# Attention kernel on one core: order tables searched anew, and one product of a constant ahead of each distance's first product and of each group of scores

**Profiler page.** The page is one execution under the profiler, slowest core; times in us unless marked ns, Lnnn a source line. Parts: engine busy times, 40 slices in busy tenths (PEclk is TensorE's granted clock), DMA queues, the critical chain, the costliest instruction groups (busy, mean ns, idle before and its releaser), DMA issues. The chain is left out here.

```text
span 2186.3 us, 43929 instructions
## 1 busy us (share of the span) xinstructions
PE 1970.1 (90%) x16511; PEld 1324.2 (61%) x16519; DVE 1592.8 (73%) x3657; ACT 861.1 (39%) x1686; POOL 762.9 (35%) x823
## 2 busy tenths in 40 slices
PE   4798998898898899899889889999799999799996
PEld 2474564565466456456446545876799999444544
DVE  6969759948947965984894895471366765899996
ACT  2022233234234123322413413323166665598894
POOL 2523512541551451363255155132266655100000
PEclk7898999999899989999989998999899999899998
DMA  3000000000000000000000000003622222301000
GB/s 116 11 1 16 1 3 16 2 21 16 1 21 9 9 16 8 16 7 17 16 1 22 17 1 21 8 6 133 251 71 72 72 71 62 95 20 44 7 9 20
DMA packets 70177, 72.46 MB, mean 33 GB/s; under 512 B 12976, under 2 KB 58592, under 8 KB 69840
## 3 DMA queue, kind: packets, MB, share of 16 engines
q1 hardware_dynamic: 61296, 51.75, 7.9%
q0 software_dynamic: 8672, 17.91, 2.3%
HBM read 38.05 MB, written 27.43 MB: 30 GB/s over the span
## 5 line engine op out<-in xcount | busy, mean ns | idle before, releaser
L669 ACT ACTIVATE a_prep<-ps 128x1536 f32<-128x1536 f32 (+1 forms) x112 | 155.7, 1390 | 329.0 <-PE ps L1304 215.9
L1839 ACT ACTIVATE b_hid<-ps,b_stage 128x128 f32<-128x128 f32 x572 | 163.6, 368 | 138.4 <-PE ps L1954 138.4
L897 DVE TENSOR_REDUCE a_mpart<-ps 128x4 f32<-128x512 f32 (+1 forms) x320 | 190.0, 655 | 32.1 <-PE ps L1245 22.4
L1824 POOL DMA_INDIRECT rows_y<-b_orow,b_target x143 | 164.3, 1149 | 119.2 <-DVE b_orow L1929 116.4
L482 POOL TENSOR_TENSOR a_X<-a_X,a_txy 128x480 f32<-128x480 f32 (+14 forms) x240 | 180.8, 771 | 59.9 <-DVE a_txy L847 58.6
L476 POOL TENSOR_TENSOR a_K<-a_K,a_yU 128x480 f32<-128x480 f32 (+14 forms) x120 | 83.7, 698 | 314.0 <-DVE a_yU L842 312.9
L1117 PE MATMUL ps<-a_txy,cst 128*128 128x480 f32 (+14 forms) x480 | 177.1, 475 | 13.2 <-DVE a_txy L829 12.3
L1954 PE MATMUL ps<-b_hTp,b_stage 128*128 128x128 f32 x1144 | 152.5, 277 | 0.0
L1963 PE MATMUL ps<-b_stage,b_hid 128*128 128x128 f32 x1144 | 151.2, 275 | 0.3 <-ACT b_hid L1839 0.3
L864 DVE TENSOR_TENSOR a_mats<-ps,cst 128x512 f32<-128x512 f32 x112 | 69.9, 684 | 108.5 <-PE ps L1146 108.5
L1954 PEld LDWEIGHTS ps<-b_hTp,b_stage 128*128 128x128 f32 x1144 | 140.5, 194 | 0.0
(11 more groups left out here) (462 smaller groups left out, 4343.5 us busy)
## 6 DMA issues: line engine op xcount, KB each, us to landing
b_hrow<-rows_h SPq DMA_DIRECT2D x143, 65.0 KB, 1.9
b_w<-in_wexp SPq DMA_DIRECT2D x16, 514.0 KB, 10.0
d_got<-rows_y SPq DMA_DIRECT2D x32, 256.0 KB, 3.9
rows_h<-a_txy SPq DMA_DIRECT2D x19, 325.0 KB, 3.2
rows_y<-b_orow,b_target POOLq DMA_INDIRECT x143, 2.4
out<-xs SPq DMA_DIRECT2D x8, 256.0 KB, 2.3
cst<-in_const SPq DMA_DIRECT2D x1, 1865.5 KB, 14.6
rows_h<-a_mats,r_slot POOLq DMA_INDIRECT x112
```

The costliest lines, as they stand in the source:

```text
L669: nc.scalar.activation(Pt[:, at:at + width, :], ps[:, 4:4 + width, :], ACT.Exp).then_inc(e_exp.sem, width)
L897: nc.vector.tensor_reduce(mpart[:, i, j, 4 * g:4 * g + 4], ps[:, 4 + n % 4, :].rearrange("p (r j) -> p r j", r=4)[:, :, 0:128 if i != j el ...
L1824: nc.gpsimd.indirect_dma_start(yrows, bass.IndirectOffsetOnAxis(target[:, p % DEEP:p % DEEP + 1], 0), orow[:, p % DEEP, :], None).then_inc ...
L1839: last = nc.scalar.activation(hid[:, p % 2, f, :], ps[:, p % 2, 128 * f:128 * f + 128], ACT.Gelu, bias=stage[:, p % 3, AT_B1 + f:AT_B1 + f ...
```

**Old kernel.**

- time, median of 3 runs: 2192.63 us
- profiled execution, its own time: 2188.12 us
- span of the profile: 2186.3 us
- mean granted TensorE clock: 0.938
- TensorE matmul busy: 1970.1 us (90%), 16511 instructions
- TensorE weight load busy (overlaps): 1324.2 us (61%)
- VectorE busy: 1592.8 us (73%)
- ScalarE busy: 861.1 us (39%)
- GpSimd busy: 762.9 us (35%)

**Task.**

```python
w = w * jax.lax.rsqrt(jnp.sum(jnp.square(w), -1, keepdims=True) + EPS_NORM)
beta = 2.0 * jax.nn.sigmoid(x @ beta_w)
g = jax.nn.log_sigmoid(x @ g_w + g_b)
...
C = jnp.einsum('bhtd,bhsd->bhts', w, w) * beta[:, :, None, :]
L = jnp.where(tri_s, C, 0.0) + jnp.eye(T, dtype=x.dtype)
Rhs = jnp.where(tri_s, jnp.einsum('bhtd,bhjd->bhtj', w, k), 0.0)
A = jax.scipy.linalg.solve_triangular(L, Rhs, lower=True, unit_diagonal=True)
qw = jnp.where(tri, jnp.einsum('bhid,bhtd->bhit', q, w), 0.0)
S = jnp.einsum('bhid,bhjd->bhij', q, k) - jnp.einsum('bhit,bhtj->bhij', qw, beta[..., None] * A)
G = jnp.cumsum(g, axis=-1)
logits = S * scale + (G[..., :, None] - G[..., None, :])
logits = jnp.where(tri, logits, -1e+30)
P = jax.nn.softmax(logits, axis=-1)
o = jnp.einsum('bhij,bhjd->bhid', P, v)
```

**Modification.** All order tables get new strings (the `pe` and `ve` strings of `ORDER`, which are not used as such, go). Two products are added to TensorE's stream. Each multiplies the bf16 identity by a broadcast of itself (128x512) into a bank that the next product of the stream overwrites with `start=True`; nobody reads it. One stands ahead of the first product of each distance from 2 to 15, in the 7 fronts that overlap a back, as a step of its own in the tables: 14 in each. It waits until the bank has been read (`e_yU(d - 2)`), but not for `tU`. The other stands ahead of the first product of each group of scores, behind the same wait as that product: 14 in each of 8 backs.

```diff
@@ -1100,6 +1093,12 @@
                         ("X", 10, 0): V.turned(), ("X", 11, 1): V.part()} if routing else {("U", 4): V.begun()}
                 for d in range(1, C):
                     n = NC * (C - d)
+                    if over_back and d >= 2:
+                        yield
+                        pe.wait_ge(*e_yU(d - 2))
+                        if ("U", d) in held:
+                            pe.wait_ge(*held["U", d])
+                        mm(ps[:, 0, :], identb[:, :], ident4b, start=True, stop=True, skip_group_check=True)
                     yield
                     pe.wait_ge(*e_tU(d - 1))
                     if d >= 2:
@@ -1291,6 +1290,8 @@
                             pe.wait_ge(*e_exp(GROUPS[k - 1][-1]))
                         elif lane == 0:
                             pe.wait_ge(*e_mulv())
+                        if lane == 0:
+                            mm(ps[:, 4, :], identb[:, :], ident4b, start=True, stop=True, skip_group_check=True)
                         some = slice(32 * g, 32 * g + (32 if i == j else 24))
                         mm(ps[:, 4 + lane, :].rearrange("p (r i) -> p r i", r=4), aux_l[some, 128 * j:128 * j + 128],
                            aux_m[some, :, 128 * i:128 * i + 128], start=True, stop=False, skip_group_check=True)
```

The tables, cut to the first string of one of them (the others change in the same way; the letters `f` grow by the 14 new steps in the two tables of TensorE for overlapping stages):

```diff
 ORDER_BEGIN = {
-    'pe': ('bbbbbbbbbfbbbbfbfbfbbbfffbbbbbbbbbbfbbbbbfffbbbbbbbbffbbbfbbbfbbbbfffbbbbbbffbbbbbffbbbbbrbbbbbfbbbb'
...
+    'pe': ('bbbbbbbbbfbbbfbfbffbbbbbbffbbbbbbbfbbbbbbfbbffbbbbbbbfbfbfbbbfbbfbbffbbbbbfbffbbbbfbbbbbfbrbbbbbffbb'
...
 ORDER_ROUTE = {
...
 ORDER_END = {
...
```

More of the change, by code:

```diff
@@ L149 @@
 ORDER = {
[L150 to L157, removed]
+    'act': ('bffbbfbbfffbfffbfbbffbbffffffbbbbbbbbbbbbbbbbbbbbbbbbbbffbbbb'),
+    'po': ('bbbbbbbfffffffffffffffbfffbfbbfbfbbfffffbffffffbffffffffffffffff'),
 }
@@ L170 @@
-    'act': ('bbffbbfbbfffbfbfffffbbbffbfffbfbbbbbbbbbbbbbbbbbbbbbbbfbfbbbb'),
-    'po': ('bbbbbbbfffffffffffffffbfffbfbbbfbbfbbfffffffffffffffffffffffffff'),
+    'pe': ('bbbbbbbbbfbbbfbfbffbbbbbbffbbbbbbbfbbbbbbfbbffbbbbbbbfbfbfbbbfbbfbbffbbbbbfbffbbbbfbbbbbfbrbbbbbffbb'
+           'bbbbffbbbbbbfbbbfffffbfbbbbbffbfbfbbfbbfbbbbbfbfbbbfbbbbffffbbfbbbbfffffbbbbbffbbfbffbbbbbbfbbbbffff'
+           'fbbbfffbfbbbbbbffffbfbbbfbbbfbfbbbfbbbffbfbbbfbbbfbfbbbbbbfbfbbbfbbbfbbbbbbbfbbbbbbbbbbfbbbbbbfbbfbb'),
@@ L172 @@
+    've': ('fbfbbfbbbffbfffbffbffffbfbffffbfffffffbfbbbffffbbbbffrffbbbbffrffbbbbfbbbbffbbbbrffbbbbffbbbbfffbbbb'
+           'fffbbbbfbbbfbffbbffbffbfbfbfbfbbfbbfbbbbbbbfbbbfbbbbffffffffffbfffffffbffffbfffffbffffffffffffffbfff'
+           'ffffffffffffffbfffffffffffffffbfffbbbbbbbbfffbb'),
 }
 ORDER_ROUTE = {
-    'pe': ('bbbbbbbbbfbbbbfbfbfbbbfffbbbbbbbbbbfbbbbbfffbbbbbbbbffbbbfbbbfbbbbfffbbbbbbffbbbbbffbbbbbrbbbbbfbbbb'
-           'bfbfbbbbfbbbbrfbffbbfrfbbbbbbbbbfbbbfbbbfbfbfbbfbbbfbfbbbfffbbfbfbbbfrbrffbfffbbbrbbbbffbffbbbbbbbbb'
-           'fffbbbbbbbfffbbbbfbfbbfbbbbbbbfffbbbbbbbfffbbbbbbbfffbbbbbbbfbbbbbbbfbbbbbbbbbfbbbbbbbfbfbb'),
@@ L177 @@
[L177 to L181, removed]
+    'pe': ('bbbbbbbbbbfbbbfbfbbfbffbbbbfbbbbbbfbbbbbbfbbfbbbfbbbfbfbbfbbbbfbfbbfbbfbbbfbbfbfbbffbbbbbfbbbrbbbffb'
+           'bbbbffbbbbbfbrbbbffffbffbrbbbbbfbbbbfbfbbbbfbfbbbbfffbbbbbfffffbbbbbbffbfffrbbbbrffbbffffbbbbrfffbbb'
+           'bfbbbbbbffbffffbbbffbbbfbbbbfbbbffbfbbbfbbbbfbbbbbbfffbbbfbfbbbbfbbbfbbbfbbfbbbbbbfbbbbbbbbbfbbbbbbf'
+           'bbfbb'),
@@ new lines @@
+    'act': ('bbbffbfffrbffffbbfbbfbfbffffffbbbbbbbbbrbbbrrrbrbrbbbrbbbbbbbbbffbbbb'),
+    've': ('fbbbfrfbbrbbfffffffbbffffbbfffffbffffffffbbbbffffbbbbffffbbbbffffbbbbfrbbbbfffbbbbfffbbbbfffbbbbfffb'
+           'bbbfffbbbbfbfbbbfbfbbfrfbfrbbfbbbbbbffbbbbbffbbbbbfbbbffrffrfrfffffrrfffffrrffffrbrbrbrfrrrfrffrfffr'
+           'frrfrfffrbffffffbrffffffffffffffffffffbfffffffffffffffbfbbffbbbbbbfffbb'),
+    'po': ('bbbbbbbffffffffffffffffffbbbbbffbbffffffbffffbfffrfffrrffrffrrrrffrfffrrrrrfffrr'),
@@ L182 @@
 }
 ORDER_END = {
[L184 to L189, removed]
@@ L190 @@
-    'act': ('bbbbbbbbbbbbbrbbbbbbbrrrrrbbrrbbbbbbbbbbbbbbbbbbb'),
-    'po': ('bbbbbrbbbbbbbrbrbbrrrrrbrrrrrrrrr'),
+    'pe': ('bwbwwwbbbbbbwbbbwbwbwbbbbbbbwwbbbbwbbbbbbbbbwwwwwwbwwwwbwwbwbbbbbrbwwwwbbwwwwbbwwwwbwwwrbbwbbbrbbbww'
+           'bwwwwwwwwbwbbwbbwbwwwwrbbbbwwwwwwwrbbbbbrwbwbwwbbbbbwwwwwwwwbbbbbwwwwwwwbbbwwwwwwwwwwbwwwwwwwwbwbwww'
+           'wbbbbbwbbbwbwwbwwbbwwbbwwbwbwbwwwwbbwwbbbbwwwwwwwwbbbwwbbbbwbbbbwwwwwwbbbbbbbbbwbbbbbbbbwbbbbbbbwwbb'
+           'bbbbbwbbbbbbwbbbbwbbbbwbbbbbbwbbbbwbbbbbbbbbbwbbbbbbbbbbwwbbbbbbbbwwwwwwwwwbwwwwbwwwwwwww'),
@@ L192 @@
+    've': ('bbrbbbbbrbbbbbrbbbbbbbbbbbbbbbbrrrbrbbbrrrrrbrbrbbbbbbbrbbbrrrrbbbbbbbbbbrbbbbbrrrrbbrbbbbbbbbbbbbbb'
+           'bbbrbbbbbbbrbbbbbbbbbbbbb'),
+    'act': ('bbbbbbbbbbbbbbrbbbbbbrrbrrbrrrbbbbbbbbbbbbbbbbbbb'),
+    'po': ('bbbbbbbrbbbbbbrbrrrrrbrrrrrrbrrrr'),
 }
```

**Predicted.** The prediction took TensorE to bound the kernel where front and back overlap. Its terms, 35 us of added products - 42 of clock regained - 5 from new tables, made about 12 us less: 2181 us, range 2148 to 2222.

**Effect.** The edit cost 3.9% of the run time.

The kernel after the change takes 2275.58 us (median of 10 runs, 2254.15 to 2286.18), the kernel before 2188.96 us in the runs beside it: a ratio of 1.0387, 95% interval 1.0353 to 1.0422. It is slower by 87 us. The profiled execution took 2258.84 us, one of the shortest, so the trace shows somewhat less of the loss than the median does.

The account below looks back on a forecast made before the run.

Parts of the forecast that it names:

- the new tables: Order tables of the whole kernel: new strings may cut waits by another 5 us.
- The products' own time: TensorE, at distances and groups of scores: 210 added products at 0.264 us each take 55 us, 35 left after absorption.
- The absorption: TensorE's later waits, idle 12 to 17 us in each 140 us: they shorten and absorb 20 of the 55 us.
- The clock that the products give back: TensorE's granted clock, about 160 to 1400 us: half of some 85 us lost returns, 42 us gained.
- The other side: TensorE: clock falls don't depend on these gaps or move elsewhere, products stay on path, about 2227 us; slower given 0.36.

**Why the prediction was wrong.**

It forecast 2181 us and faster; the kernel took 2275.58 against 2188.96 us. It had taken the new tables for a small gain of 5 us, the added products for 35 us on the path, and a clock that comes back for 42 us the other way.

**The main cause is the new order tables, through TensorE's clock.** With the new tables and neither added product the kernel took 2245.4 us against 2188.5: 57 of the 87 us. The tables were put in the sum as -5 us, on no row, and this is the step that failed. TensorE's products were the same, 9163 records in the six stages in which three streams overlap; they took 1035.6 us instead of 977.5, and its idle time rose by 8 us alone. What changed was the granted clock, 0.88 in place of 0.93: 283 us at the lower of its two levels (1.2 GHz) instead of 154, worth some 65 us of TensorE's work.

**What in the tables did it** is shown for a part. The old order made TensorE wait most for VectorE's `tU`, at the head of a distance. The new one (with its products) cut these waits in the six stages from 29.1 to 5.3 us, and put waits of up to 2.0 us between the small products of the maxima, where the longest had been 0.2 us, and waits of 1.2 to 1.6 us ahead of two later operands of the back (`mrow` and `Sdt`). After the 2.04 us wait the clock fell to half and stayed there for 7 to 17 us. With the new tables and 8 products of a constant in this one wait, the long low stretch was gone in all six stages, and the median fell by about 12 us; with all three waits filled the next one went too, and the kernel took 2214.6 us and not 2245.4. So these long falls hang on the waits ahead of them: that is shown. Net of the time of the products that filled the waits, this gave back 31 of the 57 us.

The rest stays open. A wait alone doesn't set how long the clock stays low: the kernel before waited 2.30 us for `tU` in each of the six stages, with the clock low for 3.4 us after it, and 2.2 us for `txy`, with no fall within 12 us. It had 31 falls of 5.0 us on average, and the new tables alone 28 of 10.1 us. More than half of the added low time, 76 of 130 us, lies over 125 us into a stage, where it grew from 40 to 116 us. Some of these stretches begin some 2 us behind a wait of 1.2 us, others behind no wait over 0.7 us, and in them TensorE is busy at a clock of 0.50. Filling the three waits did not shorten them: they came to 160 us, in an execution that was 15 us slower than the median of that kernel.

The Trainium skill ("TensorE: Matmul & The Clock Gate", section "A second HAM failure mode: psum-queue depth-cycling") says that frequent short idles between groups of products can make the clock swing between its two levels. This trace agrees in that a wait of 2.04 us between small products came ahead of a clock of 0.50 in all six stages.

**The products' own time** was forecast as 55 us, 20 of them absorbed by later waits. With the products alone, under the old tables, the kernel was 25.9 us slower. The price of one was about right: with both, TensorE was busy for 14.0 us more in the six stages, though 65 us less at the lower clock gave back some 32, and 46 us for 168 products are 0.28 us each against the forecast 0.264. The 112 at the groups of scores by themselves cost 30.6 us, 0.27 us each (0.14 to 0.39 by the interval). The absorption was wrong: with both, TensorE's idle time in the six stages was 100.7 us against 100.5, so none shows there.

**The clock that the products give back** was the right mechanism, a little too large. With both products under the old tables the granted clock of the runs rose from 0.934-0.940 to 0.948-0.956, and the time at the lower level in the six stages fell from 154 to 89 us, worth half of the difference, 32 us, where 42 had been forecast for the stretch from 160 to 1400 us. The 98 products at the distances alone paid for themselves: 2181.3 against 2188.5 us, ratio 0.9960 (0.9942 to 0.9978), with TensorE busy 18.6 us less than without them. The products at the scores did not: the time at the lower level was still 147 us, and the kernel was slower by about their own time.

**The other side** was named as products that stay on the path with a clock that doesn't recover, 2227 us. It allowed that the falls move elsewhere, but not that they grow: a new order that lowers the clock was not among the ways considered, and so the range ended at 2222 us.

**What to carry to other kernels.**

A new order of the same instructions is no small term: judge it by the granted clock that comes with it, not by how much TensorE waits in sum. Here a wait of 2 us beside small products cost half of the clock for the next 7 to 17 us, while the idle total hardly moved. The products of a constant paid here where they stood ahead of a wait for an operand that comes late; behind a wait, ahead of the scores, they cost their full time. Whether the side of the wait or the place in the stream makes this difference was not tested. When TensorE is the bound and its busy time grows with the same instructions, look at the granted clock before anything else.

**What the runs showed of the hardware.**

- Being busy does not by itself keep the clock up. TensorE was busy for 5.00 of 5.00 us in several windows at a clock of 0.50. In the two shown of the kernel with three waits filled, products of 24 or 32 rows, and others whose stationary operand has 32 columns, make up most of the work; that their shape is the reason was not tested.
- Waits of like length differ in what follows. Six waits of 2.04 us between small products came ahead of 7 to 17 us at 0.50, six of 2.30 us for `tU` ahead of 3.4 us, and six of 2.2 us for `txy` ahead of no fall within 12 us.
- The same program differs from stage to stage and from run to run by the clock alone: six like stages took 183 to 195 us at 0.94 to 0.87, and runs of the kernel after the change went from 2254.15 us at 0.925 to 2286.18 us at 0.908.
- Eight products of 512 columns in bf16 back to back took 1.90 us from the first start to the last end, with 0.38 us for one: (1.90 - 0.38) / 7 = 0.217 us from start to start. Standing apart in the stream, 112 of them cost 30.6 us, 0.27 us each (0.14 to 0.39 by the interval). The Trainium skill ("TensorE: Matmul & The Clock Gate", section "Wait — 56ns, not 53.3ns?") gives 215.7 ns from start to start for 512 columns at full clock; the trace agrees.
